# A two-layer AdaLN block: fifteen filler matmuls taken out and one projection moved ahead of a transpose

**Profile.** How to read it: one execution, slowest core, us unless ns; L and a number is a source line. 1 busy time by engine, 2 the same in 40 slices (tenths; PEclk the granted TensorE clock), 3 DMA queues, 4 the chain that set the end, 5 groups by cost and what they waited for, 6 DMA issues and landing times.

```text
span 645.2 us, 9231 instructions
## 1 busy us (share of the span) xinstructions
PE 505.7 (78%) x2302; PEld 311.2 (48%) x2302; DVE 454.5 (70%) x870; ACT 335.0 (52%) x667; POOL 425.1 (66%) x324
## 2 busy tenths in 40 slices
PE   7769969998997988987999884579987787848420
PEld 3224323433442433354988774135755677747320
DVE  5777998898889899976445532637780687668717
ACT  3757734774477454422433232274841887737605
POOL 2376989898999879901777777520107777777640
PEclk7969979997999869997999998799997999868675
DMA  6333344442422333003556552800026755552025
GB/s 202 83 117 119 133 144 134 139 131 87 133 104 102 114 99 98 17 18 93 170 177 181 160 149 71 261 1 1 10 63 190 230 158 172 145 130 85 33 86 142
DMA packets 47798, 75.47 MB, mean 117 GB/s; under 512 B 6434, under 2 KB 23716, under 8 KB 47620
## 3 DMA queue, kind: packets, MB, share of 16 engines
q1 hardware_dynamic: 42180, 63.48, 31.3%
q0 software_dynamic: 5568, 11.41, 6.6%
HBM read 65.76 MB, written 9.11 MB: 116 GB/s over the span
## 4 chain that ended last, share of the span: by engine, by line
PE 46%; DVE 15%; POOL 13%; issue 10%; ACT 7%; DMA 6%; DVEq 1%; SPq 1%; POOLq 0%; ACTq 0%
PE ps L1201 13%; POOL xl L481 6%; POOL y_dram L487 5%; DVE hs L1864 5%; PE ps L1164 5%; PE ps L1357 4%; PE ps L1346 4%; PE ps L1195 4%; DMA y_dram<-ys,rows_i 2%; PE ps L1400 2%; DMA xl<-h_dram,rows_i 2%; PE ps L1108 2%; PE ps L1510 1%; DVE prod L1874 1%; ACT ps L723 1%
## 5 line engine op out<-in xcount | busy, mean ns | idle before, releaser
L533 POOL TENSOR_TENSOR bu<-uT,b_sb 128x1024 f32<-128x1024 f32 x62 | 145.9, 2373 | 1.9 <-DMA b_sb<-b_rows 1.7
L1201 PE MATMUL ps<-prod,cst 128*128 128x512 f32 x256 | 130.0, 653 | 3.2 <-DVE yT L1884 3.2
L481 POOL DMA_INDIRECT xl<-h_dram,rows_i x87 | 89.2, 1025 | 61.8 <-DVE rows_i L1743 35.9
L723 ACT ACTIVATE ps<-dtT,neg_a 128x512 f32<-128x512 f32 x128 | 85.3, 684 | 54.4 <-DVE hs L1864 53.4
L487 POOL DMA_INDIRECT y_dram<-ys,rows_i x87 | 92.0, 1057 | 31.7 <-issue 24.1
L544 POOL TENSOR_TENSOR prod<-hs,c_sb 128x1024 f32<-128x1024 f32 x32 | 76.5, 2391 | 23.2 <-PE ps L1201 14.7
L1201 PEld LDWEIGHTS ps<-prod,cst 128*128 128x128 f32 x256 | 50.1, 206 | 82.7 <-issue 77.9
L1864 DVE TENSOR_TENSOR_SCAN hs<-ps,carry,bu 128x512 f32<-128x512 f32 x64 | 77.6, 1262 | 4.4 <-ACT ps L723 4.4
L1864 DVE TENSOR_TENSOR_SCAN hs<-ps,bu 128x512 f32<-128x512 f32 x64 | 73.9, 1203 | 7.0 <-ACT ps L723 6.8
L1510 PE MATMUL ps<-xt,mfr 128*128 128x128 f32 x384 | 56.5, 304 | 23.5 <-DVE freq L2063 14.4
L1510 PEld LDWEIGHTS ps<-xt,mfr 128*128 128x128 f32 x384 | 52.4, 216 | 26.0 <-issue 25.0
(11 more groups left out here) (289 smaller groups left out, 825.0 us busy)
## 6 DMA issues: line engine op xcount, KB each, us to landing
b_sb<-b_rows SPq DMA_DIRECT2D x31, 512.0 KB
mfr<-in_mf SPq DMA_DIRECT2D x48, 256.0 KB, 3.3
w1r<-in_w SPq DMA_DIRECT2D x39, 256.0 KB
c_sb<-b_rows SPq DMA_DIRECT2D x32, 256.0 KB, 3.6
w_s<-in_w SPq DMA_DIRECT2D x9, 256.0 KB, 3.9
h_dram<-h_tok SPq DMA_DIRECT2D x8, 256.0 KB
down_s<-in_down SPq DMA_DIRECT2D x1, 2048.0 KB, 10.1
xl<-h_dram,rows_i POOLq DMA_INDIRECT x87, 3.7
```

The lines of the kernel that those rows point to most:

```text
L481: pool.indirect_dma_start(xl[:, j % slots, :], None, h_dram[l], bass.IndirectOffsetOnAxis(ap=rows_i[:, 0, j:j + 1], axis=0)).then_inc(load ...
L533: nc.gpsimd.tensor_tensor(bu[:, g % RING, :, :], uT[:, c % 2, :, :], b_sb[:, k % BRING, g % 2, :].unsqueeze(1).broadcast_to([P, ND, CHUNK] ...
L723: nc.scalar.activation(decay_of(g, d), dtT[:, c % 2, d, :], ACT.Exp, scale=neg_a[:, d, n:n + 1]).then_inc(S["a_ready"], 1)
L1201: last = nc.tensor.matmul(bank(Y_BANK + d), ident, prod[:, g % RING, d, :], start=n == 0, stop=n == NS - 1)
```

**Timings so far.**

- time, median of three: 647.19 us
- the profiled execution: 647.19 us, span 645.2 us, mean granted clock 0.892
- PE busy: 505.7 us (78%), 2302 instructions
- DVE busy: 454.5 us (70%)
- ACT busy: 335.0 us (52%)
- POOL busy: 425.1 us (66%)
- line 1115 (spin), PE: 119 matmuls, 36.2 us

**Computes.**

```python
h = _layernorm(x) * (1 + ca) + sa
xn = h * (rms_weight / sqrt(mean(h * h) + EPS))
A = sigmoid(xn @ w_A + b_A)
x_el = xn @ w_x
sidegate, gate = sigmoid(xn @ w_output), sigmoid(xn @ w_sidegate)
s = gated_scan(A, x_el * sidegate)             # s[t] = A[t] s[t-1] + b[t]
x = x + ga * ((gate * s) @ w_o + h)
h = _layernorm(x) * (1 + cb) + sb
scores = h @ router_w.T + router_bias          # top 2 of 16 experts per token
```

**Change tried.** It takes the fifteen filler matmuls between mean_square(3) and project_in(1) out, and puts project_back(3) ahead of rows_router(2) on TensorE. No other engine's program changes.

```diff
             rows_in(3)
             spin(XT2, 3)
             mean_square(3)
-            spin(XT2, 15)
             project_in(1)
             project_back(0)
             project_in(2)
...
             score_second(0)
             project_back(2)
             score_second(1)
+            project_back(3)
             rows_router(2)
-            project_back(3)
             score_second(2)
             rows_router(3)
             score_second(3)
```

**After the run.** The edit cost 1.3% of the run time.

The changed kernel takes 659.77 us (median of six executions, 655.6 to 663.97) against 649.25 us (median of six, 645.65 to 662.81) for the kernel before. The ratio is 1.0131, with a 95% interval of 1.0091 to 1.017, so the change made the kernel slower by 1.3%, 8.5 us of 649 (5.9 to 11.0 by the interval). The ratio leaves out executions over 1.5% above the fastest of their kernel: of 23 executions of the changed kernel on record (652.76 to 676.49 us) 14 are left, with a mean of 656.5 us, and of the kernel before five, with 648.3 us. The profiled executions took 653.8 us after and 647.2 us before. A second comparison, further down, gave 1.0102 (1.0014 to 1.0189).

A forecast was written before the change was run, and what follows sets the result against it. Between 434 and 463 us, it took project_in(1) to wait for VectorE's bank-freeing multiply, and VectorE's routing for the last scores. Sum: 647.2 + 0 (fillers) + 1.6 (clock) + 1.25 (swap) = 650.0 us; range 646.6 to 653.6.

The forecast's parts named there:

- the fillers sit inside a wait and give back nothing when removed: Ahead of project_in(1), which waits for VectorE to free a PSUM bank: removing fifteen matmuls, 3.40 us, gives back 0.
- the clock would fall in most executions, for 1.6 us on average: At project_in(1), after some 4.1 us of TensorE idle: clock falls in most executions, not all; 1.6 us taken.
- The sign that the forecast went by: Elsewhere, TensorE busy until about 395.3 us, clock 0.74 on average from 396 to 398: it fell after less idle time.
- the swap costs 1.25 us: At the last scores: rows_router(2) slips about 1.8 us, ScalarE has 0.55 us of slack, so scores come 1.25 us later.
- 647.2 us is the level to add to: Whole kernel: the time before, 647.2 us, to which the forecast added 0, 1.6 and 1.25 us.

**Why the prediction was wrong.**

The forecast was 650.0 us, 646.6 to 653.6, from 647.2 us before: a loss of 2.8 us. It gave a loss of over 1% a chance of 0.11. Measured were 659.77 us and a ratio of 1.0131, a loss of 8.5 us (5.9 to 11.0). The direction held, the size did not.

**The main cause.** The largest part of the loss that could be located is the clock of TensorE. Without the fifteen fillers TensorE stands idle for 4.2 us ahead of the eight matmuls of project_in(1), the clock falls to half, and in the first profile of the changed kernel these matmuls take 6.57 us in place of 3.67. To see what that costs, take the stretch of the timeline from the last statistics of the first layer's expert output to the VectorE multiply that takes the last router scores; all that the change touches lies in it. With the fillers alone taken out it took 40.3 and 40.2 us in two profiles, against 37.3 us before: 2.95 us. Fifteen fillers of 8 columns in place of 512 gave 40.3 us too, so it takes matmuls that run, and fifteen instructions in the queue do not do it. The Trainium skill, "TensorE: Matmul & The Clock Gate", section "What's actually happening", says that "the default state is throttled, and activity releases the throttle"; the trace agrees, with 0.50 granted after the idle time and 1.00 again after project_in(1) had worked for some 6 us.

**That the fillers sit inside a wait and give back nothing when removed.** Right: project_in(1) is released by the same VectorE multiply with and without them.

**That the clock would fall in most executions, for 1.6 us on average.** The mechanism was right and this term was mis-sized. No run shows 1.6 us. In all six profiles of kernels whose wide fillers were gone the clock was at half in project_in(1), and each paid 2.9 to 3.1 us on the path; in two of them it had fallen already at the sum of squares ahead of the idle time, and the sum of both delays was the same. The sign that the forecast went by, a fall after less idle time elsewhere, was a good one: TensorE's last matmul ended at 395.8 us there (not 395.3), and the clock had fallen before 398.

**That the swap costs 1.25 us, by delaying the transposed rows of chunk 2 by 1.8 us against 0.55 us of slack on ScalarE.** Right in mechanism and nearly in size on this path: with the swap alone and no fall of the clock the copy of these rows came 1.9 us later, ScalarE took up 0.8 us of it before its next copy, and the stretch took 38.4 us, 1.1 us more than before. Left out was a second effect. The swap leaves TensorE waiting twice ahead of the last scores, and in one of the two profiles of the changed kernel the clock fell there, in time to stretch the last scores from 1.06 to 1.89 us; the stretch was 42.3 us and not 41.3.

**That 647.2 us is the level to add to, and that nothing else moves.** This is where the range broke: the 4.0 us (first profile) and 5.0 us (second) of the stretch, added to 647.2 us, would still have been inside it. The 647.19 us came from three executions. The medians of the kernel before in the four comparisons were 649.25, 652.31, 656.8 and 652.59 us. The executions that the ratios use average 648.3 us in the first (five of them) and 651.1, 651.4 and 650.8 us in the three later ones (56 in all). The 14 such executions of the changed kernel average 656.5 us, some 5.5 us above the later level, and in its second comparison it lay 5.6 us above the kernel before (657.0 against 651.4 us). So some 3 us of the 8.5 us are likely a low draw of the kernel before, which is not shown, as the two levels come from different comparisons. A range of 3.5 us to either side was too narrow for a kernel whose own median moves by 9 us from one chip and call to the next.

**What stays open.** The 4.0 to 5.0 us on the path are 0.6 to 0.8% and lie under the interval of the first comparison (0.9 to 1.7%) and within that of the second (0.1 to 1.9%). So 1 to 7 us of the first measurement have no place in the traces. The first profile is 6.5 us longer than before in span, 3.2 us of it behind the last row numbers for the second layer's experts (rows_i). But that part was longer in every other profile as well, by 0.5 to 6.9 us, by 3.3 us even with thirty fillers and no swap, and the one profile of before has the shortest of eleven; whether it was a lucky one, a single profile cannot tell.

Nor do the times confirm which half of the change costs more. The swap alone timed 1.0079 (1.0045 at the lower end) and then 1.0044, on average some 4 us, where the traces locate 1.1 to 2.1 us; the fillers taken out alone timed 1.0007 and then 1.0053, on average 2 us, where they locate 2.95. With the swap, the fifteen fillers and seven more in the waits that it opens the kernel timed 1.0033, some 2 us. So a cost of the swap outside the stretch is neither shown nor excluded, and that the clock ahead of project_in(1) is the larger half rests on the traces alone.

**What to carry to other kernels.**

Filler matmuls inside a wait look like 3.4 us of waste and are worth what the next dense block would lose at half clock. Here that was 2.9 us, of the 3.6 us that the block would lose if it ran at half clock from end to end. Count on the fall when the wait is as long as others ahead of which the same trace shows one: with 3.8 to 4.2 us idle it came in six profiles of six. A step moved up on an in-order engine is paid by the step it passes: look for whose result a third engine is waiting on, and take its slack off. And where the executions of one kernel spread by 2%, compare a fixed stretch between two named instructions across traces, where 0.1 us can be seen, before trusting a ratio of half a per cent, and do not take the level from three executions.

**What the runs showed of the hardware.**

The scatter of this kernel goes with the clock that it is granted. Over the executions of the kernel before in the three later comparisons (35, 17 and 30), time and mean granted clock have a correlation of -0.70, -0.80 and -0.85: the lower the clock, the longer the time. One place where it shows is the first layer's scan, where all kernels issue the same instructions: the stretch from the first to the last multiply of line 1201 took 230.2 us before and 235.4 us in a profile of the swap alone. All engines from 200 to 230 us, before (columns: stretch, length, PE, PEld (weight loads), DVE, ACT and POOL busy, granted clock, DMA share, GB/s):

```profile
200.00:230.00 30.00, 24.24 (x55) 9.95 (x54) 26.17 (x25) 14.19 (x28) 27.69 (x13) 0.88 0.38 119
```

and with the swap alone:

```profile
200.00:230.00 30.00, 21.80 (x41) 8.18 (x40) 27.73 (x21) 13.59 (x29) 20.65 (x9) 0.77 0.22 78
```

The mean clock is 0.77 against 0.88 in nearly the same part of the code, with 41 matmuls done in place of 55. The same page of the Trainium skill, same section, says that how many matmuls run at the lower clock at the start of a kernel is "run-variable". The traces show the same in the middle of this one: with the same code ahead of it, the sum of squares of chunk 3 took 1.12 or 1.13 us in seven profiles and 1.75 to 1.99 us, at a clock that had fallen, in four. That the clock is the whole cause of the scatter was not tested; GpSimd and the transfers were less busy in that stretch too.
